# First attention layer: the row of maxima is issued by GpSimd instead of SyncE

### What does this kernel compute?

```python
Q = (x @ Wq.T + bq).reshape(b, s, 16, 16)          # K and V alike
scores = (gt * scores_cross + (1.0 - gt) * scores_conv) * scale   # two bilinear forms of Q and K
scores = jnp.where(causal, scores, -jnp.inf)
attn = softmax(scores, axis=-1)
out = einsum('bhqk,bkhd->bqhd', attn, V) @ Wo.T + bo
```

### Which lines change?

`maxima(h)` goes from SyncE's program to GpSimd's. There it stands behind `split(h)` and ahead of `store(h - 1)`; the transfers, their destinations and the semaphores that they raise are the same. SyncE's program keeps the stack loads and no longer waits for `m_sb`.

```diff
             @block.sync
             def _(sp):
-                def maxima(h):
-                    sp.wait_ge(m_sb, h + 1)
-                    for half in range(2):
-                        dst = QS[h % RING][HALF * half + STK:HALF * half + AUG, :].bitcast(F32)
-                        sp.dma_start(spread(dst), mrow[h % 2][:].bitcast(F32)).then_inc(m_in[h % 2], 16)
                 opening(sp, 0)
                 stacks.load(sp, 2, 0, stack_in[2])
                 stacks.load(sp, 2, 1, stack_in[2])
-                maxima(0)
                 for half in range(2):
                     stacks.constants(sp, 3, half, pad_row, one_rows)
                     stacks.load(sp, 3, half, stack_in[3])
                 for h in range(NH0):
-                    if h + 1 < NH0:
-                        maxima(h + 1)
                     if h + RING < NH0:
                         sp.wait_ge(pv_done, PAIRS * (h + 1))
...
             @block.gpsimd
             def _(pool):
+                def maxima(h):
+                    pool.wait_ge(m_sb, h + 1)
+                    for half in range(2):
+                        dst = QS[h % RING][HALF * half + STK:HALF * half + AUG, :].bitcast(F32)
+                        pool.dma_start(spread(dst), mrow[h % 2][:].bitcast(F32)).then_inc(m_in[h % 2], 16)
...
                 for h in range(NH0):
                     split(h)
+                    maxima(h)
                     if h >= 1:
                         store(h - 1)
                     if RING <= h + 2 < NH0:
                         unpack(h + 2)
```

### What does the profiler show before the change?

One profiled execution on the slowest core, in us unless ns is written; L12 is line 12 of the kernel. 1 busy time (PEld: TensorE's weight loads), 2 busy tenths in 40 slices (PEclk: granted clock), 3 DMA queues, 4 the chain that ended last, 5 costly groups with the idle time before them and its releaser, 6 DMA issues. The chain is left out here.

```text
span 1691.4 us, 31609 instructions; the slowest of 8 cores (1669.6 to 1691.4 us)
## 1 busy us (share of the span) xinstructions
PE 1465.4 (87%) x13140; PEld 1039.8 (61%) x13140; DVE 952.8 (56%) x1928; ACT 661.0 (39%) x1267; POOL 99.4 (6%) x162
## 2 busy tenths in 40 slices
PE   6655999999999965899998999978796789788978
PEld 2543444444444342899997999945685445485547
DVE  5545788887888215954439543376322455455546
ACT  2411666666666613211102111057332345524552
POOL 2100121212121100000000000000000000000000
PEclk9865999999999867999999999999898799999999
DMA  5351121222120021221111211020397400000000
GB/s 179 121 155 63 38 53 48 53 50 51 47 57 13 9 76 38 67 67 62 50 38 53 72 59 54 13 79 1 91 233 186 148 1 1 1 20 33 1 1 16
DMA packets 82638, 101.38 MB, mean 60 GB/s; under 512 B 21180, under 2 KB 66332, under 8 KB 80831
## 3 DMA queue, kind: packets, MB, share of 16 engines
q1 hardware_dynamic: 68222, 94.66, 19.8%
q0 software_dynamic: 9216, 2.18, 0.9%
q10 hardware_dynamic: 5090, 3.05, 0.6%
HBM read 85.75 MB, written 13.20 MB: 59 GB/s over the span
## 5 line engine op out<-in xcount | busy, mean ns | idle before, releaser
L1084 DVE TENSOR_REDUCE a0s_mx<-PS 128x1 f32<-128x512 f32 (+3 forms) x688 | 350.0, 563 | 95.9 <-PE PS L1139 89.2
L1114 ACT ACTIVATE a0s_PT<-PS 128x1024 f32<-128x1024 f32 (+1 forms) x208 | 201.4, 993 | 126.7 <-PE PS L1162 122.7
L1139 PE MATMUL PS<-a0s_KS,a0s_QS 49*128 49x512 f32 (+3 forms) x688 | 218.8, 435 | 26.0 <-PEq L678 13.5
L1178 PE MATMUL PS<-a0s_PT,a0s_VU 128*17 128x384 f32 (+3 forms) x1856 | 194.4, 435 | 0.8 <-ACT a0s_PT L1114 0.8
L1139 PEld LDWEIGHTS PS<-a0s_KS,a0s_QS 49*128 49x128 f32 x688 | 116.4, 202 | 97.2 <-DVE a0s_mx L1084 55.6
L1162 PE MATMUL PS<-a0s_QS,a0s_KS 51*128 51x512 f32 (+3 forms) x640 | 164.3, 421 | 11.3 <-DMA a0s_QS<-a0s_mrow 9.3
L1419 PE MATMUL PS<-f_B,f_w_hi 128*128 128x424 f32 x384 | 138.3, 360 | 22.6 <-DVE f_B L552 14.1
L1460 ACT ACTIVATE f_tmp<-PS,f_sh 128x424 f32<-128x424 f32 x64 | 39.3, 615 | 258.6 <-PE PS L1421 248.3
L1420 PE MATMUL PS<-f_B,f_w_hi 128*128 128x424 f32 x384 | 137.2, 357 | 0.0
L1421 PE MATMUL PS<-f_B,f_w_lo 128*128 128x424 f32 x384 | 137.0, 357 | 0.0
L1420 PE MATMUL PS<-f_A,f_w_hi 128*128 128x424 f32 x320 | 113.4, 354 | 0.0
(11 more groups left out here) (250 smaller groups left out, 2441.6 us busy)
## 6 DMA issues: line engine op xcount, KB each, us to landing
strip<-kpad SPq DMA_DIRECT2D x32, 600.0 KB, 7.0
f_raw<-in_h SPq DMA_DIRECT2D x32, 512.0 KB, 3.5
a0s_QS<-q_parts SPq DMA_DIRECT2D x29, 256.0 KB
k_parts<-a0p_parts SPq DMA_DIRECT2D x16, 256.0 KB, 3.1
q_parts<-a0p_parts SPq DMA_DIRECT2D x8, 512.0 KB, 6.0
f_raw<-in_w SPq DMA_DIRECT2D x16, 256.0 KB, 2.6
a0s_KS<-k_parts SPq DMA_DIRECT2D x29, 128.0 KB
a0s_QS<-q_parts SPq DMA_DIRECT2D x29, 128.0 KB
```

The lines of the kernel that those rows point to most:

```text
L1084: nc.vector.tensor_reduce(mx[h % 2][:, q, 2 * j + half:2 * j + half + 1], ps[:, 0:width(q, j, half)], AX_X, ALU.max).then_inc(p1_read, 1)
L1114: nc.scalar.activation(pt[:, :, lo:(qc + 1) * T0], PS[:, at:at + 2, lo - qc * T0:T0], ACT.Exp).then_inc(exp_done, 1)
L1139: nc.tensor.matmul(ps[:, 0:w], QS[h % RING][tile(half, STK), q * P:(q + 1) * P], KS[h % RING][tile(half, STK), j * T0:j * T0 + w], start=n ...
L1178: mm = nc.tensor.matmul(PS[32 * g:32 * g + HD0 + 1, OB, i0 * P:T0], VU[h % RING][:, kt], probs[:, g, i0:], start=(kt == 0), stop=(kt >= ends),
```

### How long did it take before?

| what | value |
|---|---|
| time, median of 3 runs | 1699.23 us (1698.79 to 1728.99) |
| profiled execution's own time | 1693.21 us |
| its span | 1691.4 us on core 6, the slowest; 1669.6 to 1691.4 us over the cores |
| busy share of the span | TensorE 87%, VectorE 56%, ScalarE 39%, GpSimd 6% |
| 200 to 300 us | TensorE 98.53 us busy, VectorE 81.35 us, ScalarE 64.57 us, GpSimd 16.30 us; granted clock 0.97 |
| 300 to 400 us | TensorE 98.05 us, VectorE 82.94 us |
| 400 to 500 us | TensorE 98.03 us, VectorE 81.68 us |
| 145 to 165 us (the first head's pass 2 begins) | TensorE 10.41 us of 20, granted clock 0.50 |
| GpSimd's store of outputs, L1053 | 64 issues, mean 1131 ns each |
| GpSimd idle before a store | 11.3 us at most heads, ended by ScalarE's copy of the outputs |

### What was predicted before the run?

The prediction took TensorE to bound the first layer's score stage. From 1699 us it took off 6 us for the first head and added 10.5 us for the later heads, about 1703 us; range 1689 to 1722 us.

### What happened to the run time?

New time over old: 0.9969, so close to no change.

The changed kernel takes 1691.91 us (median of 22 runs), the kernel before 1697.19 us in the same series (22 runs): ratio 0.9969, 95% interval 0.9959 to 0.9979, a gain of 5.3 us (3.6 to 7.0). The forecast was 1703 us, a loss of 4 us.

The account below looks back on a forecast made before the run.

Parts of the forecast that it names:

- The bound: First layer's score stage, some 475 us: TensorE is the bound, busy over 98%, so its pause costs nearly its own length.
- The first head, a gain of 6 us: First head's row, issued from GpSimd into an empty queue, is used at about 154 us, not 159.98: gain 6 us.
- The later heads, a new wait of 0.7 us each, 10.5 us in all: Fifteen later heads: GpSimd's row takes an estimated 4.7 us to land, so TensorE newly waits 0.7 us a head, 10.5 us.
- SyncE freed, and its loads in the row's way: First head: SyncE no longer waits, the fourth stack's loads start earlier and can eat part of the gain; no size given.
- The other side: Strongest counter-case: the transfer lands within 3.5 us of issue, no later head waits, only the first head's gain stays: 1692 us.

### Why was the prediction wrong: a landing time taken from another transfer?

The main cause of the outcome: the first head's row of maxima no longer stands behind the loads of the stacks until they are through. TensorE's wait ahead of its first pass 2 fell from 9.3 to 11.1 us to 2.4 to 3.6 us, and the time from the row's cast to the second head by 7.5 us on the mean of the cores. With the first row alone issued by GpSimd the kernel took 0.996 of the time before, with the other fifteen alone 1.0011.

- The bound. The prediction took TensorE for the bound of the score stage, so that a wait of it costs its length. That held: the second head's split to the last head's took 384.47 us before and 384.46 us after on core 6 (382.1 and 382.5 us in the mean of the cores), so the 7.5 us won ahead of it were not given back within the stage.
- The first head, a gain of 6 us. The size was about right (5.7 us less wait on the core that the prediction read, 7.5 to 8.4 us on the others), but in part by luck, and its reason was only half right. It took 6 us to the landing from GpSimd's output stores of 34 KB; the row's transfer lands in 2.4 us at the later heads and took 5.1 to 6.3 us at the first, with stack loads under way beside it. What the 3 to 4 us between the two are made of was not tried. (Its words put two issues of 1.1 us ahead of the landing, its time of 154 us only one.) It said further that GpSimd's row gains by going into a queue that is empty. But a row issued by ScalarE, whose last load had been issued over 20 us earlier, still waited 8.4 to 10.3 us. What is full is behind the queues: the stack loads read a source repeated twice (a broadcast, outermost size 2), and while they were outstanding exactly two DMA packets were under way in 70 to 83% of the time from 120 to 145 us. With the same row from ScalarE in transfers whose outermost size is 16 and not 2, the wait fell to 3.3 to 3.9 us. With every such load cut into two of 16 rows it was gone, with SyncE as the issuer, and the kernel took 1677.27 us against 1697.51 us, 0.9876 of the time. GpSimd's row has outermost size 2 as well, but its data moved in eight packets of 4096 B where SyncE's and ScalarE's moved in 64 of 512 B, which fits that it was held up less; no run tests this by itself.
- The later heads, a new wait of 0.7 us each, 10.5 us in all. This is the step that failed, and it turned the sign. It took the row's landing from the output stores of GpSimd (6.2 and 5.5 us, drawn on to 4.7 us at 16 KB) and the issue from their mean of 1.13 us. The row lands in 2.4 us and an issue takes 0.61 us, against 4.6 us from the first issue to the use. Only the last head waited, 0.4 to 0.5 us, so the term is under 1 us and not 10.5 us. The stores write to DRAM, four of them in flight, and the row goes from SBUF to SBUF. The prediction drew the size on, and named the four in flight as a reason why the 4.7 us might be too long, but took off only 0.5 us a head for it. Which of these differences makes the 2 to 3 us was not tried.
- SyncE freed, and its loads in the row's way. The prediction said that the fourth stack's loads, which now start earlier, could eat a part of the first head's gain, and gave no figure. With GpSimd issuing all rows and SyncE still waiting as before, the wait for the row was 3.1 to 4.5 us, no shorter than the 2.4 to 3.6 us of the changed kernel. So the earlier loads ate nothing that the traces show.
- The other side. The prediction named what came as its strongest counter-case: a landing within 3.5 us, no later wait, 1692 us (1699 less 6 is 1693). The range of 1689 to 1722 us held the time, but the forecast was slower by 4 us and the kernel became faster by 5.3 us.

Of the 7.5 us in the trace the kernel's time shows 5.3 us (interval 3.6 to 7.0). In the profiled execution after, three of eight cores waited 10.5 to 11.2 us for the opening's loads, ahead of anything that the change touches, and the other five 2.3 to 2.7 us. Single cores show such waits also in kernels whose first row is issued by SyncE or ScalarE, but in the one profiled execution of the kernel before none waited over 4.1 us. The time is that of the slowest core, so such a core hides part of the gain. That this is the missing 2 us is argued and not shown.

The rule of the Trainium skill on the number of DMA engines of a transfer (page "DMA: Bandwidth & Descriptors", section "Why a DMA increments its semaphore by 16 and not by 1": the largest number up to 16 that divides the outermost sizes of both sides, and for SyncE and ScalarE the lowest-numbered engines) would have told before the run that a row from SyncE or ScalarE shares two DMA engines with the loads; the runs agree with it. The same page, section "Issuing engines are not separate DMA queues", states that transfers from all issuers interleave on the same sixteen DMA engines, which agrees with the ScalarE run's 8.4 to 10.3 us.

### What carries over to other kernels?

When a small transfer lands late, look at the busy share of the DMA engines before you blame the issuer's queue: here a flat share of about one tenth beside outstanding loads meant that two DMA engines did the work. Look then for transfers with a small outermost size, here a broadcast of 2, and cut those; in this kernel that gave 0.9876 of the time, where moving the small transfer away gave 0.9969. And take a landing time from a transfer of the same kind (source, destination, number in flight), not from one of nearly the same size.

### What did the runs show of the hardware?

- Loads of a source with an outermost size of 2 kept the sixteen DMA engines at about 0.1 and the core at some 50 GB/s; as two loads of 16 rows each, the same bytes ran mostly at 0.7 to 0.9 and 106 to 204 GB/s while they lasted. In the first case exactly two packets were under way in 70 to 83% of the time from 120 to 145 us, on every core, and never fewer.
- GpSimd's transfer of the same shape, [2,16,128] from [32,128], was held up less in that backlog: it landed after 5.1 to 6.3 us at the first head, where SyncE's and ScalarE's took some 13 us, and after 2.4 us in the median over all heads. What the first head's extra 3 to 4 us are was not tried; the fourth head's row landed after some 2.4 us with narrow loads under way beside it. Its data went in packets of 4096 B, theirs in packets of 512 B.
- An issue of this transfer takes 0.61 us on GpSimd, about the 0.64 us of SyncE.
- Where the wait was shorter the granted clock rose sooner: 0.50 before, 0.61 after and 0.78 with the loads in halves, in the stretch from 145 to 165 us, where TensorE was busy for 10.41, 16.14 and 19.70 us of 20. The rise moved with pass 2: from the first pass 2 on, in stretches of 4 us, the granted clock was 0.50 (its lower level, 1.2 of 2.4 GHz) in two, then 0.56 to 0.62, then 1.00, on the slowest core of each of the three kernels. The shorter wait gave nothing on top of its own length: from the first pass 2 to the second head's split it took 21.4 to 21.6 us before, after and with the loads in halves, mean of the cores.
